# Expert weights in thirds among the loads of six attention rounds, and three stores moved behind a row transfer

## The chip, the cores and the metric

The kernel runs on one core of a Trainium2 chip. The engines named here are TensorE (PE, with its weight loads PEld), VectorE (DVE), ScalarE (ACT), GpSimd (POOL) and SyncE (SP), which computes nothing and issues most of the DMA transfers. Transfers that SP issues go through one queue, over 16 DMA engines (called the rings in the text). The metric is the device time of one execution in microseconds (us); smaller is better.

## The reference

One decoder layer on 8 sequences of 256 tokens with 256 channels, 16 heads of 16 channels. Three blocks follow each other, each with a layer norm ahead of it and its input added behind it: self-attention (normed and rotated queries and keys), cross-attention over 77 context rows with a two-layer network behind it, and a mixture of 8 experts of which each token takes two.

```python
x = x + _L0_attn_ref(_layernorm(x), w_qkv, w_proj, b_proj, q_gamma, q_beta, k_gamma, k_beta)
x = x + _L0_xattn_ref(_layernorm(x), ctx_768, Wq, bq, Wk, bk, Wv, bv, W1, b1, W2, b2)
x = x + _L0_ffn_ref(_layernorm(x), wg, w1, w3, w2)

# inside _L0_attn_ref, by head
attn = softmax(einsum('bqhd,bkhd->bhqk', q * D ** -0.5, k))
out = einsum('bhqk,bkhd->bqhd', attn, v)

# inside _L0_ffn_ref, for the two experts that a token takes
h1, h3 = x @ w1[e].T, x @ w3[e].T
y = (silu(h1) * h3) @ w2[e].T
```

## The kernel before

The program is written by hand, engine by engine; each engine runs its instructions in the order of the code and waits on semaphores. It has four stages: projections of all 8 sequences, 8 self-attention rounds (one sequence each, rounds 0 to 7), 8 cross-attention rounds, and 39 blocks of 128 routed rows through the experts. Rounds 0, 1, 6 and 7 are written out, rounds 2 to 5 are two passes of a loop of two rounds (class `Round`; `rounds`).

Queries and keys are kept in DRAM as bfloat16 terms (`qk_terms`) and loaded as stacks of 96 rows for a head (`qst`, `kst`, two buffers, one for even and one for odd rounds). A round's 16 heads are loaded in four quarters of four heads: `load(r, part)` issues two transfers of 192 KB, `qst` and then `kst` (L571). `load(r, part)` first waits until the exponents of the same quarter two rounds before are computed (semaphore `A["st"]`), because it writes over that buffer.

TensorE works on three rounds at once. In round r it computes the exponents of r (`pe_exponents`, L582), the scores of r + 1 from head slot 5 on and the first five scores of r + 2 (`pe_score`, L452). A score needs the quarter of its slot; slot 0 of r + 2 is the first to need quarter 0 of r + 2, and it stands behind the exponents of slot 11. VectorE takes the largest score of each row (`dve_max`, L462). After slot 15 it splits the maxima into three terms (`dve_split_max`, the last step is L531), TensorE turns them (`pe_max_rows`, L542), ScalarE copies them out (`mT`, L552), and SP sends them in three transfers of 8 KB behind the query stack (`sp_max_rows`, L557). The exponents of the next round need them. Beside it run the output projection, the residual (L1380) and, two rounds later, the cross-attention's query projection, whose three terms (`q2T`) SP stores to DRAM in three transfers of together 768 KB (`store_queries`, L563).

The experts' weights lie in one tensor, `moe`, of 8 experts with 12 KB in each partition (1.5 MB an expert). They are loaded into the memory that the projections used (`early`); the first four fit there as soon as the projections are over. SP loads one whole expert in each of rounds 2 to 5 (`load_expert`, L717), and the other four in cross rounds 2 to 5. TensorE waits for all of them once, ahead of the expert blocks.

SP's order in a round r of 2 to 5 is: quarter 3 of r + 1, the residual rows of r (L713), a whole expert, quarter 0 and quarter 1 of r + 2, the query stores of r - 2, the turned maxima of r + 1, quarter 2 of r + 2, and the store of the residual of r - 1 (L721). In rounds 6 and 7 the quarters are replaced by halves of the cross-attention's stacks (`load_cross`). The lines that set this order before the change:

```python
residual(r)
if r.pair is not None:
    load_expert(r.count(1, -2))
...
if r.at(2):
    load(r.at(2), 0)
    load(r.at(2), 1)
...
if r.at(-2):
    store_queries(r.at(-2))
sp_max_rows(sp, *((A, r.at(1)) if r.at(1) else (C, Round(0))))
```

Of the kernel before, what the change touches and what calls it, by code (L numbers as in the profile page):

```python
# [38 lines left out]
E = 8  # L39
# [14 lines left out]
GROUPS = H // GROUP  # L54
HALF = H // 2
LOADS = 16 * 2
STORES = 16 * (len(Q_STORES) + len(K_STORES))

SETS = [range(first, min(first + 3, H)) for first in range(0, H, 3)]
# [115 lines left out]
def decoder_layer(nc, t, out):  # L175
    ctx = ExitStack()
    with ctx:
# [16 lines left out]
        early = sb("early", [P, E * 3 * 2 * HID])  # L194
# [196 lines left out]
        c_moe = sem("c_moe")  # L391
# [261 lines left out]
        def _(sp):  # L653
# [20 lines left out]
            def load(r, part):  # L674
                wait(sp, A["st"], r.count(H, (part + 1) * GROUP - 2 * H))
                load_stacks(sp, r, slice(part * GROUP, (part + 1) * GROUP), qk_terms[r.count(1)][0],
                            qk_terms[r.count(1)][1], kst, A["stack"][r.side][part])
# [33 lines left out]
            def residual(r):  # L711
                wait(sp, a_x1, r.count(1, -1))
                sp.dma_start(resid[r.side][:], t["x"][:, bass.ds(r.count(TT), TT), :]  # L713
                             ).then_inc(a_res[r.side], 16)

            def load_expert(e):
                sp.dma_start(moe[:, bass.ds(e, 1), :], t["moe"][:, bass.ds(e, 1), :]).then_inc(c_moe, 16)  # L717

            def store_residual(r):
                sp.wait_ge(a_x1, r.count(1, 1))  # L720
                sp.dma_start(x1_dram[r.count(1)], x_new[r.side][:]).then_inc(a_x1st[r.side], 16)  # L721

            def store_queries(r):
                sp.wait_ge(a_q2t, r.count(1, 1))
                store_parts(sp, q2_terms[r.count(1)], q2T[r.side], Q_STORES, a_q2st[r.side])

            def load_cross(r, half):
                wait(sp, C["st"], r.count(UNITS, (half + 1) * UNITS // 2 - 2 * UNITS))
                load_stacks(sp, r, slice(half * HALF, (half + 1) * HALF), q2_terms[r.count(1)],
                            k2_terms[:, :, r.count(1), :], k2st, C["stack"][r.side][half])  # L730

            def self_round(r):
                if r.last:
                    sp.wait_ge(A["st"], H * (NB - 1))
                    load_cross(Round(0), 1)
                elif not r.first:
                    load(r.at(1), 3)
                residual(r)
                if r.pair is not None:
                    load_expert(r.count(1, -2))  # L740
                if r.opening:
                    sp.wait_ge(p_store[r.own], STORES * (NB // 2))
                    if r.own == 1:
                        sp.wait_ge(p_vsb, NB)
                if r.at(2):
                    load(r.at(2), 0)
                    load(r.at(2), 1)
                elif r.at(1):
                    for i in range(2):
                        sp.wait_ge(a_q2st[i], 2 * 16 * len(Q_STORES))  # L750
                    sp.wait_ge(A["st"], H * (NB - 2) + HALF)
                    load_cross(Round(0), 0)
                else:
                    sp.wait_ge(A["st"], H * (NB - 1) + HALF)
                    load_cross(Round(1), 0)
                if r.first:
                    store_terms(Round(NB - 1))
                if r.at(-2):
                    store_queries(r.at(-2))
                sp_max_rows(sp, *((A, r.at(1)) if r.at(1) else (C, Round(0))))  # L760
                if r.at(2):
                    load(r.at(2), 2)
                if r.at(-1):
                    store_residual(r.at(-1))
            rounds(sp, self_round)


# [889 lines left out]
        def _(pe):  # L1657
# [362 lines left out]

            pe_values(pe, C, Round(NB - 1), GROUPS - 1)

            pe.wait_ge(c_moe, 16 * E)
            pe.wait_ge(C["max"], len(SETS) * NB)
            pe.wait_ge(C["mT"], NB)
            pe.wait_ge(C["exp"], UNITS * NB)
# [177 lines left out]
```

## Time and profile before

| | us |
|---|---|
| median of the 3 runs shown | 718.35 (715.93 to 721.93) |
| the profiled execution's own time | 721.17 |
| its span, first to last instruction | 719.4 |
| PE busy in the span | 610.2 (85%) |
| DVE busy | 383.3 (53%) |
| ACT busy | 300.9 (42%) |
| POOL busy | 210.5 (29%) |
| mean granted TensorE clock | 0.901 of full speed |

The profile is one execution. Busy time of an engine says how much it did; what an engine waited for is told by its timeline, where the idle time before an instruction stands in brackets with what ended it. The chain of waits goes back from the last instruction through what released each step. The granted clock is a share of 2.4 GHz: 1.00 is the upper of its two levels, 0.50 the lower one (1.2 GHz); a value between is a mean over a stretch. A transfer has a time on SP's queue, in which SP issues it, and a time from issue to landing.

### The profile page before, as it was taken

To read this page: it belongs to the slowest core of one execution; us is meant where nothing else is said; L and a number is where in the kernel's file an instruction comes from. 1 tells how busy PE (TensorE), PEld (TensorE's weight loads), DVE (VectorE), ACT (ScalarE), POOL (GpSimd) and SP (SyncE) were. 2 spreads that over 40 slices of the span, in tenths; PEclk is the share of its full clock that TensorE was granted. 3 is DMA by queue.
4 is the path that set the end of the run, shared out by engine and by line. 5 is a ranking of instruction groups with operands and counts; after the bars stand their busy time and mean duration, and the time that the engine had idled before them with its cause. 6 is when DMAs were issued, how large, how long until landed. Compare 5 with 4: busy or idle time off the path is not lost.

```text
span 719.4 us, 13309 instructions
## 1 busy us (share of the span) xinstructions
PE 610.2 (85%) x3594; PEld 398.8 (55%) x3595; DVE 383.3 (53%) x1044; ACT 300.9 (42%) x599; POOL 210.5 (29%) x420
## 2 busy tenths in 40 slices
PE   5998468889887887777898887779989999999994
PEld 4776434446554554455565655455645666666663
DVE  5589998877786754432766666313442222222221
ACT  3698636456665663423433433223312222222220
POOL 1533321221122220210334433313333332222233
PEclk9999979998998997576878887789999999999998
DMA  8559685376666544525666321112342322222220
GB/s 316 176 137 268 197 232 176 104 206 220 168 211 195 148 119 124 127 59 170 190 210 212 102 71 53 46 45 39 68 114 48 51 40 44 45 39 38 45 30 10
DMA packets 87827, 88.03 MB, mean 122 GB/s; under 512 B 21393, under 2 KB 73361, under 8 KB 86241
## 3 DMA queue, kind: packets, MB, share of 16 engines
q1 hardware_dynamic: 80048, 78.34, 37.3%
q0 software_dynamic: 7152, 8.55, 7.0%
q10 hardware_dynamic: 576, 0.54, 0.2%
q8 instruction: 23, 0.38, 0.2%
q14 instruction: 28, 0.22, 0.1%
HBM read 51.03 MB, written 36.90 MB: 122 GB/s over the span
## 4 chain that ended last, share of the span: by engine, by line
PE 47%; DMA 13%; issue 12%; DVE 10%; POOL 5%; SPq 4%; ACT 4%; DVEq 3%; POOLq 2%; ACTq 0%
PE bank L2050 14%; PE bank L2069 7%; DMA kst<-qk_terms 6%; PE bank L1913 4%; PE bank L615 3%; DVE maxes L462 2%; POOL routed L920 2%; PE bank L1925 2%; PE bank L452 2%; PE bank L1794 2%; PE bank L582 2%; PE bank L2059 2%; DMA out<-kst,tokens 2%; DVEq L1319 1%; PE bank L1674 1%
## 5 line engine op out<-in xcount | busy, mean ns | idle before, releaser
L2050 PE MATMUL bank<-early,kst 128*128 x312 | 146.3, 613 | 8.3 <-DVE wp L1613 5.3
L2050 PEld LDWEIGHTS bank<-early,kst 128*128 128x128 f32 x312 | 60.6, 197 | 71.0 <-issue 69.3
L462 DVE TENSOR_REDUCE maxes<-bank 128x2 f32<-128x512 f32 x128 | 80.8, 680 | 15.5 <-PE bank L452 15.1
L595 ACT ACTIVATE probs<-bank 128x512 f32<-128x512 f32 x128 | 71.8, 597 | 37.1 <-PE bank L582 25.4
L2069 PE MATMUL bank<-early,kst 128*128 x312 | 75.5, 386 | 0.1
L452 PE MATMUL bank<-kst,qst 96*128 96x256 bf16 x256 | 50.0, 297 | 29.6 <-DVE maxes L462 12.4
L949 POOL DMA_INDIRECT out<-kst,tokens x39 | 61.2, 1569 | 38.7 <-issue 37.8
L1218 ACT ACTIVATE kst<-bank 128x512 f32<-128x512 f32 x39 | 23.3, 597 | 106.0 <-PE bank L2050 101.8
L2069 PEld LDWEIGHTS bank<-early,kst 128*128 128x128 f32 x312 | 57.4, 194 | 7.0 <-issue 0.5
L582 PE MATMUL bank<-qst,kst 99*128 99x256 bf16 x256 | 47.9, 291 | 6.0 <-ACT probs L595 5.2
L452 PEld LDWEIGHTS bank<-kst,qst 96*128 96x128 bf16 x256 | 22.6, 103 | 48.7 <-issue 36.7
L493 DVE TENSOR_REDUCE maxes<-bank 128x6 f32<-128x462 f32 (+1 forms) x48 | 26.1, 576 | 41.7 <-PE bank L482 41.6
L1223 ACT COPY kst<-bank 128x512 f32<-128x512 f32 x39 | 22.8, 586 | 60.0 <-PE bank L2059 60.0
L1613 DVE SCALAR_TENSOR_TENSOR wq<-kst,bank 128x512 f32<-128x512 f32 x19 | 14.2, 748 | 59.1 <-PE bank L2050 57.0
L514 ACT ACTIVATE probs<-bank 77x512 f32<-77x512 f32 x64 | 34.3, 586 | 25.2 <-PE bank L503 21.0
L1619 DVE COPY kst<-bank 128x256 f32<-128x256 f32 x39 | 16.6, 424 | 52.0 <-PE bank L2069 41.6
L864 POOL TENSOR_TENSOR early<-early 128x256 f32<-128x256 f32 x32 | 28.3, 905 | 42.1 <-ACT early L996 42.1
L615 PE MATMUL bank<-probs,v2pad 77*32 77x256 f32 x256 | 26.4, 492 | 16.8 <-DMA v2pad<-v_dram 16.0
L1613 DVE SCALAR_TENSOR_TENSOR wp<-kst,bank 128x512 f32<-128x512 f32 x20 | 15.0, 748 | 46.3 <-PE bank L2050 43.8
L946 POOL TENSOR_TENSOR tokens<-q2T,zero 128x1 int32<-128x1 int32 x39 | 7.1, 181 | 107.4 <-DVE kst L1619 76.3
L615 PE MATMUL bank<-probs,early 128*32 128x256 f32 x512 | 38.4, 424 | 0.0
L920 POOL DMA_INDIRECT routed<-rows,pos x32 | 31.9, 997 | 19.9 <-issue 19.9
(190 smaller groups left out, 1074.2 us busy)
## 6 DMA issues: line engine op xcount, KB each, us to landing
early<-in_moe SPq DMA_DIRECT2D x8, 1536.0 KB, 9.7
qk_terms<-early SPq DMA_DIRECT2D x16, 384.0 KB, 4.0
qst<-q_terms SPq DMA_DIRECT2D x16, 384.0 KB, 4.0
kst<-routed SPq DMA_DIRECT2D x39, 132.5 KB, 2.1
qst<-qk_terms SPq DMA_DIRECT2D x24, 192.0 KB, 3.4
kst<-qk_terms SPq DMA_DIRECT2D x24, 192.0 KB, 4.8
qk_terms<-early SPq DMA_DIRECT2D x16, 256.0 KB, 3.8
q_terms<-q2T SPq DMA_DIRECT2D x8, 384.0 KB, 2.9
```

What stands on the lines that cost most here:

```text
L452: last = nc.tensor.matmul(bank[SCORE_BANKS[slot]][:, qt * keys:(qt + 1) * keys], qst[r.side][0:ROWS, slot, qt * P:(qt + 1) * P], kstk[r.si ...
L462: nc.vector.tensor_reduce(maxes[:, slot, :], bank[SCORE_BANKS[slot]][:, 0:TT * keys].rearrange("p (t k) -> p t k", t=TT), axis=X, op=ALU.m ...
L514: nc.scalar.activation(probs[0:M, g % 2, at:at + 2, 0:S], bank[2 + u % 2][0:M, :].rearrange("p (n s) -> p n s", n=2), ACT.Exp).then_inc(C[ ...
L582: last = nc.tensor.matmul(bank[2 + slot % 2][0:size, kt * S:(kt + 1) * S], kstk[r.side][0:AUG, slot, kt * P:kt * P + size], qst[r.side][0: ...
L595: nc.scalar.activation(probs[0:size, g % 2, slot % GROUP, 0:tiles * S], bank[2 + slot % 2][0:size, 0:tiles * S], ACT.Exp).then_inc(A["exp" ...
L615: last = nc.tensor.matmul(bank[4 + chunk][32 * j:32 * j + 32, half * S:(half + 1) * S], vp[r.side][0:size, kt, HEADS[g * GROUP + j], :], p ...
L920: nc.gpsimd.indirect_dma_start(out=routed, in_=rows3[r.side][:, tt, :], in_offset=None, out_offset=bass.IndirectOffsetOnAxis(ap=pos[r.side ...
L949: nc.gpsimd.indirect_dma_start(out=out, in_=result[r.side], in_offset=None, out_offset=bass.IndirectOffsetOnAxis(ap=tokens[:], axis=0), bo ...
L1613: nc.vector.scalar_tensor_tensor(hid[r.side], act1[r.side], gate[r.side], up_bank(r, 1)[:, :], ALU.mult, ALU.mult).then_inc(m_hid, 1)
L1913: last = nc.tensor.matmul(bank[6 + c // 2][:, (c % 2) * S:(c % 2 + 1) * S], w1[:, k, c * P:(c + 1) * P], attn2T[r.side][:, k, :], start=(k ...
L2050: last = nc.tensor.matmul(up_bank(r, i)[:, :], xsT[r.side][:, k, :], moe[:, bass.ds(expert, 1), at:at + HID].rearrange("p o n -> p (o n)") ...
L2069: last = nc.tensor.matmul(result_bank(r)[:, 0:D], hidT2[r.side][:, k, :], moe[:, bass.ds(expert, 1), at:at + D].rearrange("p o n -> p (o n)"),
```

## The change

One whole expert in each of rounds 2 to 5 becomes twelve parts of 1,024 words in each partition (512 KB, a third of an expert): in rounds 2 to 5 one part behind quarter 0 and one behind quarter 1, in rounds 6 and 7 two parts behind the first half of a cross-attention stack. The same bytes of the same four experts are loaded. The query stores move from before the turned maxima to the end of the round's list, behind quarter 2 and the residual's store. The wait ahead of the expert blocks counts 12 parts and 4 whole experts in place of 8 experts. The other engines' instructions are unchanged but for line numbers.

```diff
--- before.py
+++ after.py
@@ -54,6 +54,7 @@
 GROUPS = H // GROUP
 HALF = H // 2
 LOADS = 16 * 2
+PART = 2 * 512
 STORES = 16 * (len(Q_STORES) + len(K_STORES))
 
 SETS = [range(first, min(first + 3, H)) for first in range(0, H, 3)]
@@ -713,6 +714,10 @@
                 sp.dma_start(resid[r.side][:], t["x"][:, bass.ds(r.count(TT), TT), :]
                              ).then_inc(a_res[r.side], 16)
 
+            def load_experts_part(at):
+                words = bass.ds(at, PART)
+                sp.dma_start(early[:, words], t["moe"].rearrange("p e n -> p (e n)")[:, words]).then_inc(c_moe, 16)
+
             def load_expert(e):
                 sp.dma_start(moe[:, bass.ds(e, 1), :], t["moe"][:, bass.ds(e, 1), :]).then_inc(c_moe, 16)
 
@@ -736,32 +741,38 @@
                 elif not r.first:
                     load(r.at(1), 3)
                 residual(r)
-                if r.pair is not None:
-                    load_expert(r.count(1, -2))
                 if r.opening:
                     sp.wait_ge(p_store[r.own], STORES * (NB // 2))
                     if r.own == 1:
                         sp.wait_ge(p_vsb, NB)
                 if r.at(2):
                     load(r.at(2), 0)
+                    if not r.opening:
+                        load_experts_part(r.count(2 * PART, -4 * PART))
                     load(r.at(2), 1)
+                    if not r.opening:
+                        load_experts_part(r.count(2 * PART, -3 * PART))
                 elif r.at(1):
                     for i in range(2):
                         sp.wait_ge(a_q2st[i], 2 * 16 * len(Q_STORES))
                     sp.wait_ge(A["st"], H * (NB - 2) + HALF)
                     load_cross(Round(0), 0)
+                    load_experts_part(8 * PART)
+                    load_experts_part(9 * PART)
                 else:
                     sp.wait_ge(A["st"], H * (NB - 1) + HALF)
                     load_cross(Round(1), 0)
+                    load_experts_part(10 * PART)
+                    load_experts_part(11 * PART)
                 if r.first:
                     store_terms(Round(NB - 1))
-                if r.at(-2):
-                    store_queries(r.at(-2))
                 sp_max_rows(sp, *((A, r.at(1)) if r.at(1) else (C, Round(0))))
                 if r.at(2):
                     load(r.at(2), 2)
                 if r.at(-1):
                     store_residual(r.at(-1))
+                if r.at(-2):
+                    store_queries(r.at(-2))
             rounds(sp, self_round)
 
 
@@ -2020,7 +2031,7 @@
 
             pe_values(pe, C, Round(NB - 1), GROUPS - 1)
 
-            pe.wait_ge(c_moe, 16 * E)
+            pe.wait_ge(c_moe, 16 * (12 + E // 2))
             pe.wait_ge(C["max"], len(SETS) * NB)
             pe.wait_ge(C["mT"], NB)
             pe.wait_ge(C["exp"], UNITS * NB)
```

The first place is on SP, in the first round of the loop (rounds 2 and 4), from the residual rows on. `early<-in_moe` is the expert, `qst0` and `kst0` are quarter 0 of the round after next; an ISA row sets a transfer's address. Before:

```order
L713 DMA resid0<-in_x 128x512
L717 ISA
L717 DMA early<-in_moe 128x3072
L172 REGISTER_ALU
L571 ISA [waits a_st]
L571 DMA qst0<-qk_terms 96x1024
L571 ISA
L571 DMA kst0<-qk_terms 96x1024
```

And now:

```order
L714 DMA resid0<-in_x 128x512
L173 REGISTER_ALU
L572 ISA [waits a_st]
L572 DMA qst0<-qk_terms 96x1024
L572 ISA
L572 DMA kst0<-qk_terms 96x1024
L719 ISA
L719 DMA early<-in_moe 128x1024
```

Quarter 0 now stands directly behind the residual rows, and a third of an expert stands behind it.

The second place is on SP in the same round, at the turned maxima (`qst1<-mT`); `q2_terms<-q2T0` are the query stores. Before, they stood ahead of the maxima:

```order
L563 ISA [waits a_q2t]
L563 DMA q2_terms<-q2T0 128x6x256
L563 ISA
L563 DMA q2_terms<-q2T0 128x4x256
L563 ISA
L563 DMA q2_terms<-q2T0 128x2x256
L557 DMA qst1<-mT 1x16x256 [waits a_mT]
L557 DMA qst1<-mT 1x16x256 x2
```

Now a part of an expert stands ahead of the maxima, and behind them quarter 2, the residual's store (`x1_dram`) and then the first of the stores:

```order
L719 DMA early<-in_moe 128x1024
L558 DMA qst1<-mT 1x16x256 [waits a_mT]
L558 DMA qst1<-mT 1x16x256 x2
L173 REGISTER_ALU
L572 ISA [waits a_st]
L572 DMA qst0<-qk_terms 96x1024
L572 ISA
L572 DMA kst0<-qk_terms 96x1024
L725 REGISTER_ALU
L726 ISA [waits a_x1]
L726 DMA x1_dram<-x_new1 128x512
L564 ISA [waits a_q2t]
```

The maxima and quarter 2 moved ahead of the three stores; the stores now stand between them and the next round's quarter 3.

## Rows read from the trace of the kernel before

**Rows 1.** TensorE's timeline, waits in brackets: start, us, line, operation, idle before.
```profile
161.35 0.60 PE L452 MATMUL bank<-kst,qst 96*128 96x256 bf16 x2 [3.08 <-DMA kst<-qk_terms]
...
183.16 0.39 PE L452 MATMUL bank<-kst,qst 96*128 96x256 bf16 x2 [2.04 <-DMA kst<-qk_terms]
...
204.65 0.39 PE L452 MATMUL bank<-kst,qst 96*128 96x256 bf16 x2 [2.38 <-DMA kst<-qk_terms]
...
227.53 0.60 PE L452 MATMUL bank<-kst,qst 96*128 96x256 bf16 x2 [4.49 <-DMA kst<-qk_terms]
```

**Rows 2.** Chain of waits: start, us, step; first and last of four.
```profile
150.08 11.15 DMA kst<-qk_terms
...
215.26 12.16 DMA kst<-qk_terms
```

**Rows 3.** SP's timeline: start, us of issue, line, transfer; rounds 2 to 4.
```profile
142.31 1.77 SPq L557 DMA_DIRECT2D qst<-mT  x3
...
154.53 0.32 SPq L571 DMA_DIRECT2D kst<-qk_terms  x1
163.42 1.90 SPq L563 DMA_DIRECT2D q_terms<-q2T  x3
...
187.75 1.79 SPq L557 DMA_DIRECT2D qst<-mT  x3
...
192.50 0.33 SPq L571 DMA_DIRECT2D kst<-qk_terms  x1
...
193.67 0.37 SPq L717 DMA_DIRECT2D early<-in_moe  x1
...
194.82 0.51 SPq L571 DMA_DIRECT2D kst<-qk_terms  x1
```

**Rows 4.** Line L717 in rounds 2 to 5, four expert loads: issue to landing.
```profile
DMA to landing us min/median/max: 9.5/11.1/12.5
```

**Rows 5.** Line L571 at 124.9 to 126.9 (round 0), then 235.5 to 236.3 (round 6).
```profile
DMA to landing us min/median/max: 3.2/3.5/4.4
...
DMA to landing us min/median/max: 3.6/4.3/5.0
```

**Rows 6.** VectorE's timeline: the last step of splitting the maxima, rounds 1 and 2.
```profile
141.34 0.19 DVE L531 TENSOR_TENSOR mterms<-mrest,mterms 128x32 bf16<-128x32 f32 x1
...
160.05 0.19 DVE L531 TENSOR_TENSOR mterms<-mrest,mterms 128x32 bf16<-128x32 f32 x1
```

**Rows 7.** TensorE's timeline: turning the maxima at the ends of rounds 1 and 5.
```profile
141.59 0.28 PE L542 MATMUL bank<-ident,mterms 128*128 128x128 bf16 x2 [0.35 <-DVE mterms L531]
...
229.64 0.42 PE L542 MATMUL bank<-ident,mterms 128*128 128x128 bf16 x2
```

**Rows 8.** Busy time by stretch; behind POOL the granted clock, DMA share, GB/s.
```profile
144.00:233.50 89.50, 76.51 (x619) 45.70 (x618) 66.99 (x145) 52.33 (x107) 18.33 (x65) 0.89 0.69 201
141.53:160.24 18.71, 16.08 (x143) 9.60 (x143) 16.12 (x36) 11.51 (x23) 4.96 (x18) 1.00 0.69 194
...
233.50:270.90 37.40, 32.75 (x299) 20.37 (x298) 24.07 (x61) 25.21 (x52) 8.78 (x31) 0.94 0.50 135
```

**Rows 9.** Timelines of round 2: TensorE at three places, VectorE at slots 10 to 13.
```profile
146.61 0.60 PE L582 MATMUL bank<-qst,kst 99*128 99x256 bf16 x4
...
153.69 0.83 PE L452 MATMUL bank<-kst,qst 96*128 96x256 bf16 x4
...
157.88 0.39 PE L582 MATMUL bank<-qst,kst 99*128 99x256 bf16 x2
...
153.39 2.47 DVE L462 TENSOR_REDUCE maxes<-bank 128x2 f32<-128x512 f32 x4
```

**Rows 10.** Landing in rounds 2 to 5: query stores (L563), turned maxima (L557).
```profile
DMA to landing us min/median/max: 2.8/3.1/4.4
...
DMA to landing us min/median/max: 1.8/2.1/3.0
```

**Rows 11.** TensorE's timeline: the first exponents of cross round 0.
```profile
272.23 1.04 PE L503 MATMUL bank<-qst,k2st 99*77 99x256 bf16 x4 [0.97 <-DMA qst<-mT]
```

## The prediction

> **What bounds the kernel now.** I read the page's engine shares first, then the chain of waits, then TensorE's timeline for its idle times, and last SP's own timeline, because the chain crosses SP's queue. TensorE (PE) is busy 76.5 of the 89.5 us of self-attention rounds 2 to 5 [rows 8], so what can be gained there lies where it stands still, and that is for long at one place only: once in each of these rounds the first score of the round after next (L452) waits for a load of stacks, 3.08 + 2.04 + 2.38 + 4.49 = 12.0 us [rows 1]. The chain of waits names the same four loads, 11.15 us at the first and 12.16 us at the last from issue to landing [rows 2]. Each is the second half of a quarter-0 load, issued right behind a whole expert of 1.5 MB [rows 3], and that expert lands 9.5 to 12.5 us after its issue [rows 4]. With no expert ahead the same kind of load lands in 3.2 to 4.4 us, or 3.6 to 5.0 us behind a store and another quarter [rows 5]. So the expert makes quarter 0 late.
>
> What is next behind this wait? Round 2 shows it, because before its wait it ran undisturbed: from the end of one split of the maxima (141.34 + 0.19 = 141.53) to the end of the next (160.05 + 0.19 = 160.24) are **18.7 us** [rows 6]. In that stretch TensorE's granted clock is 1.00 (2.4 GHz), VectorE is busy 16.1 and PE 16.1 of 18.7 us, and the DMA rings 0.69 [rows 8]. The split that ends it comes after PE's last work ahead of the wait (157.88 + 0.39 = 158.27 [rows 9]), so a VectorE chain sets this length, not PE. From round to round, measured at the transposes of the maxima (L542), the four rounds take 229.64 - 141.59 = **88.05 us** [rows 7].
>
> **The change part by part.** *Expert out of the way of quarter 0.* Four rounds of 18.7 us are 74.8 us against 88.05: 13.2 us less. The same from the other side: without the four waits 88.05 - 12.0 = 76.1 remain, so the waits are 12.0 of it, and 1.2 us is all that the low clock after each wait (a mean of 0.89 in these rounds, against 1.00 in the undisturbed stretch [rows 8]) and the order of issue can have cost.
> The Trainium skill, "TensorE: Matmul & The Clock Gate", section "HAM oscillation — how this bites in real kernels", counts half of all time at the low clock as lost in a matmul kernel that waits for DMA again and again. By it the sum would be that of the clock rival below. The trace does not agree: what lies above 74.8 us besides the waits is 1.2 us, since the slow matmuls stand beside VectorE's chain.
>
> *Is quarter 0 early enough?* I count from the issue of the turned maxima (mT, L557), 142.31 for round 2 [rows 3]. PE wants quarter 0 at 158.27, that is at +16.0, and quarter 3 (slots 12, 13) at 153.69, at +11.4 [rows 9]. In round 4 SP issued the last half of quarter 3 at 192.50 - 187.75 = +4.75 and of quarter 0 at +7.07 [rows 3]. Now three query stores (1.90 us of SP for the three [rows 3]) stand before both, and one expert issue (0.37 us [rows 3]) goes from before quarter 0: about +6.7 and +8.6. Landing in 5.0 us puts quarter 0 at +13.6. If the following part (0.5 MB) and the stores slow it by what they move, at 201 GB/s per 0.69 of the rings = 291 GB/s [rows 8], 0.5 MB is 1.8 us: +15.4. Either is before +16.0: nothing is left of the wait.
>
> *Quarter 3 behind the stores.* Landing in 5.0 us it comes at +11.7 against +11.4; the stores are 0.75 MB, at 291 GB/s 2.7 us, and they land 2.8 to 4.4 us after issue [rows 10], so the last, issued at about +5, is through by about +9. Lower bound: nothing (+11.4 holds when the load finds the rings free as in round 0, 3.2 us). Upper bound: all 2.7 us on top, in rounds 3 to 6, 4 x 3.0 = 12 us. I take +11.5 to +12.5: PE waits 0.1 to 1.1 us, and VectorE, which takes slot 12 as the third of four from 153.39 on, at 154.6, 0.7 us after PE's 153.9 [rows 9], hides 0.7 of it. Cost 0 to 0.4 us in each of four rounds; I take 0.2 x 4 = **0.8 us**.
>
> *Stores behind the maxima.* The three rows of maxima go out up to 1.9 us earlier. In round 2 exponents begin at 146.61, +4.3 [rows 9]; the third row is issued by +1.8 [rows 3] and lands 1.8 to 3.0 us later [rows 10], so this is not waited for in an undisturbed round either: no gain counted. The stores are next asked for by ScalarE two rounds later, and by SP in round 6 ahead of a load that waits for slot 7's exponents anyhow, as quarter 1 does in round 2 (154.53, +12.2 [rows 3]), 3 us after the stores have landed: nothing; if that cover failed, SP would lose what is over +12.2.
>
> *Parts in the rounds.* Rounds 2 to 5 load two parts (1 MB) in place of 1.5 MB. The second part stands behind quarter 1 and is issued at about 155 (quarter 1 goes out at 154.53 [rows 3]), 6 us before the next maxima at 142.3 + 18.7; a third of the expert's 9.5 to 12.5 us is 3.2 to 4.2 us, so it is gone by then. Were it not, the maxima would land later by what is left of it. Rounds 6 and 7 load 1 MB more each: their rings are busy 0.50 of 37.4 us [rows 8], 18.7 us, and 2 MB at 291 GB/s add 7.2: 25.9 of 37.4. Hidden; uncovered they would cost 7.2. Behind them the first cross round waits 0.97 us for its maxima [rows 11], which now go out ahead of the stores; the stores (1.9 us of SP) now stand before that round's value load instead. Between -1.0 and +1.0: I take 0.
> The wait on the expert semaphore counts 16 transfers in place of 8, all long landed; the cross rounds' four whole experts are unchanged: nothing.
>
> **Sum:** -12.0 - 1.2 + 0.8 = **-12.4 us**. Against the profiled execution's own 721.17 us (span 719.4 and 1.8 around it) that is 708.8; the runs shown have a median of 718.35, 2.8 below that execution, so **706.0 us** is forecast.
>
> **The rivals.**
> *Quarter 3 takes the wait over.* Three stores of 0.75 MB now stand before it and its margin is about nothing (+11.7 against +11.4). Against it: these stores stood before the maxima and quarter 2 so far, and no wait followed. At the upper bound it gives 12 of 13.2 us back: 718.35 - 13.2 + 12 = **717**.
> *The wait shrinks by half only.* Quarter 0 now stands behind stores, quarter 3 and the residual, and a part follows close. If it landed 8 to 9 us after issue, at +17, about half of the 12.0 us and of the clock's cost stays: **712**. For it: the first half of quarter 0 already shares the rings. Against: +15.4 by the bound above.
> *Clock.* A mean clock of 0.89 over 89.5 us, of the levels 1.0 and 0.5, puts 0.22 x 89.5 = 19.7 us at 1.2 GHz [rows 8]. If PE set the length there, half of it, 9.8 us, would come back on top of the 12.0 of waits: 718.35 - 21.8 = **696.6**. Round 2, paced by VectorE, speaks against it.
> *Slower: the rings become the bound.* Place: rounds 2 to 5, with 18 transfers in place of 17. Rings are busy 0.69 x 89.5 / 4 = 15.4 us a round [rows 8]; 0.5 MB less is -1.8, so 13.6 of 18.7. To end over 1% slower these rounds must reach (88.05 + 7.2) / 4 = 23.8 us, ring time of 10 us more, 5 us for each part: from there it decides, and gives **726** or more. No row comes near.
> The Trainium skill, "DMA: Bandwidth & Descriptors", speaks for this rival: section "Bandwidth" asks for transfers of at least 1 MiB, and "Anatomy of one DMA — SWDGE (gpsimd) path" counts a fixed 2.0 us beside the bytes, measured on GpSimd's path. An estimate by it is 3.2 us for a part and 5.6 for an expert, 0.8 us more a round, and the forecast would be 3 us later if nothing hid it. In this trace transfers issued 0.5 us apart overlap [rows 3, 5].
>
> **How the numbers follow.** Forecast 0.66 (own range 703 to 710), quarter 3 0.12, half the wait 0.11, clock 0.07, slower 0.04. About 1% (7.2 us) is what a measurement of this kernel can tell from no change. Below 711.2 lie the forecast, the clock and some of the half case: 0.78; within 1% the rest of the half case and quarter 3: 0.18; slower 0.04. The range 701 to 713 leaves out the clock case (0.07) below, and quarter 3 and slower above in so far as they go to their ends (about 0.13).
>
> **What would show it.** In the profile after: L452's waits for stacks in rounds 2 to 5 gone or under 0.5 us each; quarter 0 landing 4 to 7 us after its issue; L542 to L542 18.5 to 19.3 us in these rounds; granted clock over 0.95 there; rounds 6 and 7 unchanged to 1 us. Wrong would be: a new wait at L452 for slot 12, of over 1 us, in rounds 3 to 6; a wait of L582 for the maxima's rows; rounds of 20 us or more with the rings above 0.9; or the cross rounds growing by as much as the self rounds lose.

## The result, and the profile after

The changed kernel takes 711.12 us, the median of 19 runs (707.42 to 718.26), beside 721.82 us for the kernel before (714.14 to 728.11, also 19 runs). The ratio is 0.9878, with a 95% interval of 0.9848 to 0.9907: 1.2% faster, 8.8 us. The forecast was 706.0 us in a range of 701 to 713: the time lies in the range, and a gain of over 1% was the likeliest case, but 12.4 us were expected and 8.8 to 10.7 us (ratio, medians) came. Of the 5.1 us between 706.0 and 711.12, 3.5 lie in the base: the forecast took off from 718.35, the median of three runs, and the kernel before now has 721.82. The profiled execution of the change took 712.62 us.

Its TensorE timeline has none of the four waits of [rows 1] left; the line is L453 now (the diff's first line moves all after it by one, and later ones by up to eleven). In rounds 2 to 5 one wait for stacks remains, and it is that of slot 12, for quarter 3:

```profile
174.87 0.61 PE L453 MATMUL bank<-kst,qst 96*128 96x256 bf16 x4 [0.73 <-DMA kst<-qk_terms]
```

Turning the maxima marks the ends of the rounds, as in [rows 7]; here at the ends of rounds 1, 2 and 5:

```profile
143.16 0.29 PE L543 MATMUL bank<-ident,mterms 128*128 128x128 bf16 x2 [0.39 <-DVE mterms L532]
...
161.87 0.29 PE L543 MATMUL bank<-ident,mterms 128*128 128x128 bf16 x2 [0.73 <-DVE mterms L532]
...
217.39 0.27 PE L543 MATMUL bank<-ident,mterms 128*128 128x128 bf16 x2 [0.21 <-DVE mterms L532]
```

The four rounds take 217.39 - 143.16 = 74.23 us, 13.8 us less than in the profile before, and round 2 takes 18.71 us. Busy time by stretch, with the columns of [rows 8] (rounds 2 to 5, round 2, rounds 6 and 7, the first cross-attention round, and the expert stage):

```profile
144.00:218.00 74.00, 69.56 (x604) 41.63 (x608) 64.46 (x141) 50.47 (x105) 18.25 (x64) 1.00 0.70 204
143.16:161.87 18.71, 17.30 (x151) 10.39 (x153) 16.13 (x36) 12.69 (x26) 4.82 (x18) 1.00 0.56 171
217.40:252.40 35.00, 31.03 (x298) 19.31 (x301) 25.78 (x61) 24.89 (x52) 8.39 (x31) 1.00 0.67 185
252.40:276.20 23.80, 13.60 (x122) 8.45 (x121) 11.38 (x32) 8.98 (x20) 4.04 (x20) 0.92 0.53 153
...
439.40:710.00 270.60, 247.13 (x925) 154.61 (x925) 73.59 (x291) 67.90 (x134) 84.40 (x113) 0.95 0.25 46
```

The granted clock in rounds 2 to 5 is 1.00 (2.4 GHz) throughout, against 0.89 before, and the rings stay at 0.70. Rounds 6 and 7 carry 2 MB of expert parts at 0.67 of the rings, 0.50 before, and are no longer for it.

SP's timeline in round 4, to be held against [rows 3] (L558 the turned maxima, L564 the query stores, L572 the quarters, L719 the expert parts):

```profile
181.45 2.39 SPq L558 DMA_DIRECT2D qst<-mT  x3
...
185.71 2.12 SPq L564 DMA_DIRECT2D q_terms<-q2T  x3
188.54 0.52 SPq L572 DMA_DIRECT2D qst<-qk_terms  x1
189.25 0.61 SPq L572 DMA_DIRECT2D kst<-qk_terms  x1
...
191.27 0.32 SPq L572 DMA_DIRECT2D kst<-qk_terms  x1
191.79 0.37 SPq L719 DMA_DIRECT2D early<-in_moe  x1
...
194.06 0.37 SPq L719 DMA_DIRECT2D early<-in_moe  x1
199.87 0.53 SPq L558 DMA_DIRECT2D qst<-mT  x1
```

From issue to landing of this round's quarter 3 (line L572 at 188.4 to 189.4), its quarter 0 (190.7 to 191.4) and its two parts (L719):

```profile
DMA to landing us min/median/max: 3.0/3.4/3.7
...
DMA to landing us min/median/max: 3.8/4.4/5.1
...
DMA to landing us min/median/max: 6.3/6.4/6.6
```

The last half of quarter 0 goes out 191.27 - 181.45 = 9.8 us after the maxima and has landed 5.1 us later at the latest, at +14.9; TensorE wanted it at +16.0 in round 2 of the kernel before.

What came back as a loss stands in the first cross-attention round. Ahead of its value load (L787) SP now issues the three stores:

```profile
253.61 1.78 SPq L558 DMA_DIRECT2D qst<-mT  x3
...
256.06 2.08 SPq L564 DMA_DIRECT2D q_terms<-q2T  x3
258.39 0.63 SPq L572 DMA_DIRECT2D qst<-q_terms  x1
...
259.78 0.60 SPq L787 DMA_DIRECT2D v2pad<-v_dram  x1
```

And TensorE, which no longer waits for the turned maxima there as in [rows 11], stands still at its first matmul with those values instead:

```profile
264.53 0.64 PE L616 MATMUL bank<-probs,v2pad 77*32 77x256 f32 x8 [3.37 <-issue]
```

In the profile before, SP's value load and the same matmul, which came without a wait:

```profile
272.61 0.49 SPq L776 DMA_DIRECT2D v2pad<-v_dram  x1
...
278.92 0.64 PE L615 MATMUL bank<-probs,v2pad 77*32 77x256 f32 x8
```

The chain of waits after the change has VectorE's last step ahead of it, and then nothing that it could name:

```profile
261.31 0.46 DVE attnT L644
261.77 2.76 issue
264.53 0.64 PE bank L616 x8
```

What that wait is for, the experiments tell.

### The profile page after: what moved, and what is told of

Read it like the earlier page. It is cut to its first block, busy times and chain, and to the rows that moved or that the text cites. A ratio compares the mean times of both kernels' runs of the same rounds, so it can differ in the third digit from the quotient of the medians.

```text
span 710.8 us, 13317 instructions
## 1 busy us (share of the span) xinstructions
PE 604.2 (85%) x3586; PEld 395.2 (56%) x3595; DVE 380.4 (54%) x1044; ACT 300.7 (42%) x599; POOL 209.9 (30%) x420
## 4 chain that ended last, share of the span: by engine, by line
PE 43%; DVE 15%; issue 14%; DMA 8%; DVEq 5%; POOL 5%; ACT 4%; SPq 3%; POOLq 2%; another core or an unknown queue 0%; ACTq 0%
PE bank L2061 15%; PE bank L2080 7%; DVE maxes L463 4%; PE bank L1924 3%; POOL routed L931 2%; PE bank L1936 2%; PE bank L616 2%; DMA out<-kst,tokens 2%; PE bank L1819 2%; PE bank L2070 2%; PE bank L453 2%; DMA resid<-x_dram 1%; DVEq L1330 1%; PE bank L1685 1%; DMA v2pad<-v_dram 1%
## 5 line engine op out<-in xcount | busy, mean ns | idle before, releaser
L2061 PEld LDWEIGHTS bank<-early,kst 128*128 128x128 f32 x312 | 61.1, 199 | 74.2 <-issue 72.5
L453 PE MATMUL bank<-kst,qst 96*128 96x256 bf16 x256 | 48.7, 285 | 18.9 <-DVE maxes L463 13.0
L583 PE MATMUL bank<-qst,kst 99*128 99x256 bf16 x256 | 45.8, 275 | 6.0 <-ACT probs L596 5.3
L453 PEld LDWEIGHTS bank<-kst,qst 96*128 96x128 bf16 x256 | 20.8, 100 | 39.5 <-issue 24.1
L421 POOL TENSOR_TENSOR newton<-rstd 128x2 f32<-128x2 f32 x48 | 9.6, 199 | 86.1 <-DVE rstd L441 81.5
```

What stands on the lines that cost most here:

```text
L453: last = nc.tensor.matmul(bank[SCORE_BANKS[slot]][:, qt * keys:(qt + 1) * keys], qst[r.side][0:ROWS, slot, qt * P:(qt + 1) * P], kstk[r.si ...
L583: last = nc.tensor.matmul(bank[2 + slot % 2][0:size, kt * S:(kt + 1) * S], kstk[r.side][0:AUG, slot, kt * P:kt * P + size], qst[r.side][0: ...
L2061: last = nc.tensor.matmul(up_bank(r, i)[:, :], xsT[r.side][:, k, :], moe[:, bass.ds(expert, 1), at:at + HID].rearrange("p o n -> p (o n)") ...
```

## The experiments

### One profile is not the kernel: the stages in several executions

The profiles were read by stages, each from its first to its last row of one kind: to the turning of the maxima at the end of round 1; from there the four rounds 2 to 5; rounds 6 and 7; the first cross-attention round; the other cross rounds up to the first expert matmul; and the expert stage to the end of the span. All in us; the last six rows are experiments told below.

| profile | span | start | rounds 2-5 | 6 | 7 | cross 0 | cross 1-7 | experts |
|---|---|---|---|---|---|---|---|---|
| before | 719.4 | 141.59 | 88.05 | 18.88 | 17.85 | 22.85 | 162.78 | 267.40 |
| f1_before_again | 708.9 | 141.78 | 82.42 | 18.36 | 16.61 | 21.36 | 160.83 | 267.54 |
| h3_before_look | 719.8 | 146.23 | 84.77 | 19.54 | 17.92 | 21.13 | 163.97 | 266.24 |
| h4_before_look | 720.7 | 143.50 | 85.00 | 18.99 | 17.91 | 22.92 | 165.54 | 266.84 |
| after | 710.8 | 143.16 | 74.23 | 18.27 | 16.75 | 23.78 | 163.22 | 271.39 |
| e4_change_again | 710.6 | 142.12 | 74.42 | 18.34 | 17.93 | 25.05 | 161.56 | 271.18 |
| f2_change_again | 712.2 | 143.46 | 75.10 | 18.29 | 17.98 | 25.94 | 163.21 | 268.22 |
| j2_change_again | 708.2 | 143.15 | 75.10 | 18.21 | 17.94 | 25.10 | 161.72 | 266.98 |
| e1_parts_only | 707.9 | 142.55 | 74.97 | 18.33 | 17.97 | 22.57 | 162.49 | 269.02 |
| e2_stores_only | 724.1 | 145.48 | 89.19 | 18.56 | 17.71 | 23.83 | 160.92 | 268.41 |
| e3_whole_behind | 708.1 | 143.11 | 75.21 | 18.21 | 17.94 | 24.97 | 160.92 | 267.74 |
| h1_last_stores_ahead | 706.4 | 142.01 | 75.80 | 18.19 | 16.56 | 23.04 | 162.47 | 268.33 |
| h2_last_stores_after_values | 702.5 | 141.88 | 74.54 | 18.21 | 17.97 | 20.32 | 161.54 | 268.04 |
| j1_after_values_again | 708.3 | 146.53 | 75.66 | 18.19 | 17.82 | 21.72 | 160.96 | 267.42 |

The means of the four profiles of the change less those of the four of before: start -0.3, rounds 2 to 5 -10.35 (74.71 less 85.06), round 6 -0.7, round 7 +0.1, cross round 0 +2.9 (24.97 less 22.07), the other cross rounds -0.85, experts +2.4; in sum -6.75, beside the timed 8.8. One profile of before weighs on this: its 710.77 us (span 708.9) lie below the lowest of all other executions of that kernel timed here (711.9); without it the sum is -9.5, with -11.2 in rounds 2 to 5.

### The two parts of the change apart

**e1_parts_only**: the thirds in their new places, the query stores left ahead of the turned maxima (against the change).

```diff
                 if r.first:
                     store_terms(Round(NB - 1))
+                if r.at(-2):
+                    store_queries(r.at(-2))
                 sp_max_rows(...)
...
-                if r.at(-2):
-                    store_queries(r.at(-2))
```

> Half of the change: the expert in thirds as in the change, the query stores left ahead of the turned maxima. Measured by the four rounds from the turning of the maxima at the end of round 1 to that at the end of round 5 (88.05 us before, 74.23 in the change). My theory: the thirds alone free quarter 0, so the rounds take 74 to 76 us and the ratio to before is 0.984 to 0.991, as the change's. Rival: the stores in front of the maxima and of quarter 2 are the next wait and the move is what lets the rounds get short; then 78 to 82 us, an idle time of PE before L582 or L452 of 1 to 2 us a round, ratio 0.990 to 0.996.

Measured: 709.82 us, ratio to before 0.9853 (0.9795 to 0.991). Rounds 2 to 5 take 74.97 us, as in the change. TensorE's waits for the maxima show that the order matters a little there, but the four rounds are no longer for it:

```profile
167.29 0.61 PE L583 MATMUL bank<-qst,kst 99*128 99x256 bf16 x4 [0.84 <-DMA qst<-mT]
...
186.19 0.61 PE L583 MATMUL bank<-qst,kst 99*128 99x256 bf16 x4 [0.83 <-DMA qst<-mT]
```

**e2_stores_only**: the stores moved behind the maxima, whole experts where they were, ahead of quarter 0.

```diff
+                if r.pair is not None:
+                    load_expert(r.count(1, -2))
...
                     load(r.at(2), 0)
-                    if not r.opening:
-                        load_experts_part(r.count(2 * PART, -4 * PART))
                     load(r.at(2), 1)
-                    if not r.opening:
-                        load_experts_part(r.count(2 * PART, -3 * PART))
```

(against the change; the parts in rounds 6 and 7 go too.)

> The other half: the query stores behind the maxima as in the change, the whole experts left ahead of quarter 0. My theory: the waits of L452 for quarter 0 stay, 10 to 14 us in all, the four rounds take 86 to 90 us, ratio 0.995 to 1.005. Rival: a part of the wait came from the stores (SP held up until the query terms are there, then 1.9 us of issue); then quarter 0 is issued 1 to 2 us earlier against PE, the waits sum to 4 to 8 us, the rounds take 80 to 84 us, ratio 0.989 to 0.995.

Measured: 725.52 us, ratio 1.0055 (1.0014 to 1.0097). All four waits are there, 2.71 + 3.60 + 4.37 + 2.44 = 13.1 us, and rounds 2 to 5 take 89.19 us:

```profile
164.88 0.39 PE L452 MATMUL bank<-kst,qst 96*128 96x256 bf16 x2 [2.71 <-DMA kst<-qk_terms]
...
187.47 0.61 PE L452 MATMUL bank<-kst,qst 96*128 96x256 bf16 x2 [3.60 <-DMA kst<-qk_terms]
...
211.16 0.61 PE L452 MATMUL bank<-kst,qst 96*128 96x256 bf16 x2 [4.37 <-DMA kst<-qk_terms]
...
233.04 0.39 PE L452 MATMUL bank<-kst,qst 96*128 96x256 bf16 x2 [2.44 <-DMA kst<-qk_terms]
```

So the whole gain is the experts', and the move of the stores alone gains nothing: by the ratio it costs 1 to 7 us. Its rounds 2 to 5 are longer than in all four profiles of before, and in the first cross-attention round it has the wait of the change at the first values, with no expert moved:

```profile
283.00 0.64 PE L615 MATMUL bank<-probs,v2pad 77*32 77x256 f32 x8 [1.91 <-issue]
```

**e3_whole_behind**: whole experts, but issued behind quarter 1; the stores as in the change. It tells the place of the transfer from its size (against the change; the parts in rounds 6 and 7 go too).

```diff
                     load(r.at(2), 0)
-                    if not r.opening:
-                        load_experts_part(r.count(2 * PART, -4 * PART))
                     load(r.at(2), 1)
-                    if not r.opening:
-                        load_experts_part(r.count(2 * PART, -3 * PART))
+                    if r.pair is not None:
+                        load_expert(r.count(1, -2))
```

> Place without size: a whole expert of 1.5 MB behind quarter 1 in rounds 2 to 5, none in rounds 6 and 7, stores as in the change. If only the place ahead of quarter 0 matters, the rounds take 74 to 77 us and the ratio is that of the change, 0.984 to 0.991. If the size matters too, the expert (9.5 to 12.5 us to landing, issued some 6 us before the maxima) makes the next maxima or quarter 2 late by 3 to 6 us a round: idle time at L582 or at slot 8 of L452, rounds of 84 to 92 us, ratio 0.995 to 1.005.

Measured: 712.21 us, ratio 0.9888 (0.9846 to 0.993), and 75.21 us for rounds 2 to 5: the same as with thirds. The place does it all, and the cut into thirds nothing that shows. The rival, that 1.5 MB behind quarter 1 would make the next maxima or quarter 2 late by 3 to 6 us a round, has fallen with it: the one wait for the maxima in these rounds is 0.66 us.

**e4_change_again**: the change itself, for a second profile beside these three.

> The changed kernel, unedited, for a second profile. In the first one the self rounds gave 13.8 us but the span only 8.6: the stage of the expert blocks (first L2061 to the end) took 271.4 us against 267.4 before, and the start 1.6 us more. If that is a matter of the single execution, this profile shows an expert stage elsewhere between 265 and 273 us. If the change itself costs it, it is 270 to 273 us again, with accumulating stores landing after 4.2 to 4.4 us in blocks 6 to 9, and 3.7 to 3.9 in the kernels that keep the whole expert.

Measured: 712.07 us, ratio 0.9845 (0.9773 to 0.9916). Rounds 2 to 5 repeat to 0.2 us, and so did the longer expert stage, 271.18 us.

### Where the missing microseconds are: the expert stage?

In the first two profiles of the change the expert stage was 4 us longer than before. VectorE takes an expert block's result only when the add of an earlier block to the output has landed. Its timeline in the change, and the chain of waits there (start, us, step; of the adds shown each takes 4.2 to 4.4 us, and three at the same place in the profile before 3.7 to 3.9):

```profile
530.68 0.42 DVE L1630 COPY kst<-bank 128x256 f32<-128x256 f32 x1 [3.29 <-DMA out<-kst,tokens]
...
536.45 0.43 DVE L1630 COPY kst<-bank 128x256 f32<-128x256 f32 x1 [3.44 <-DMA out<-kst,tokens]
...
542.06 0.42 DVE L1630 COPY kst<-bank 128x256 f32<-128x256 f32 x1 [3.37 <-DMA out<-kst,tokens]
```

```profile
526.24 4.42 DMA out<-kst,tokens
...
532.03 4.39 DMA out<-kst,tokens
...
537.76 4.21 DMA out<-kst,tokens
```

**f1_before_again** and **f2_change_again** are one profile more of either kernel; **g1_before_noadd** and **g2_change_noadd** take the adds away in each of the two: the stores write their rows, the sum over a token's two experts is left out, and the waits for the stores stay:

```diff
-                    bounds_check=TOKENS - 1, oob_is_err=False, compute_op=ALU.add).then_inc(m_added, 16)
+                    bounds_check=TOKENS - 1, oob_is_err=False).then_inc(m_added, 16)
```

> The kernel before, unedited, for a second profile by stage. Over the six profiles so far the stage of the expert blocks (first matmul of the first layer to the end) took 267.4 us before, 268.4 with the stores alone, 267.7 with whole experts behind quarter 1, 269.0 with the thirds alone, and 271.4 and 271.2 in the changed kernel. If that length is a matter of the single execution (whether TensorE waits 0.8 or 3.0 us for an accumulating store around block 13, and then runs at the low clock), this profile may show anything from 267 to 272. If the changed kernel itself loses 4 us there, it is 267 to 268.5 again. In both cases the four rounds take 87 to 90 us.

> The changed kernel a third time. Single execution: an expert stage anywhere from 267 to 272 us. Systematic: 271 to 271.5 once more. The four self rounds 74 to 75 us either way.

> The kernel before, with the 39 final stores writing their rows instead of adding them to what lies in DRAM (the sum over a token's two experts is left out). POOL waits for each of these stores before the next, so their landing, 3.8 to 4.5 us in blocks 5 to 14, sets when TensorE may go on there. If the read and add make the landing, it falls to 2 to 3 us, the wait of TensorE around block 13 goes and the expert stage is 262 to 266 us, ratio 0.993 to 0.998. If they cost nothing, 267 to 269 and a ratio of 1.

> The same edit in the changed kernel (the sum over a token's two experts is left out). The two kernels without the add are to be compared: if what the change gains in the self rounds (13.8 us) is partly given back at the accumulating stores, the difference between this pair is 12 to 15 us (0.980 to 0.983 of each other), with expert stages alike to 1 us. If the loss lies elsewhere or is a scatter of the runs, the pair differs as the originals do, by 8 to 10 us (0.986 to 0.989).

Measured: without the adds the kernel before takes 716.06 us and the change 707.41 us; their ratios to the plain kernel before (719.97 us, timed beside them) are 0.993 (0.9893 to 0.9968) and 0.9817 (0.9771 to 0.9863). Their expert stages are 265.58 and 264.94 us, alike. A store without the add lands after 2.3 to 3.9 us (median 2.4, g1), with it after 3.2 to 5.9 us (median 3.8, before; both at 500 to 600 us). But the two kernels are 8.65 us apart, as the plain ones are: had the change lost 4 us at the adds, taking the adds away would have given them back to it alone. It gave 3.9 us to the kernel before, and 2.6 to 4.7 us to the change, held against its medians in other runs (709.99 to 712.07). f2 had 268.22 us for its expert stage, and j2 later 266.98, as short as before. A length of 271 us is what two of the four profiles of the change show and none of the others (e1 comes next with 269.02), so these runs do not show that the change lengthens the stage; why the adds land later in some executions stays open. Ahead of the experts g1 and g2 repeat the two kernels: 83.76 and 75.04 us for rounds 2 to 5, 21.26 and 25.78 us for the first cross round.

f1 showed something else: its waits behind the experts are 2.10 + 1.09 + 2.09 + 2.22 = 7.5 us, not 12.0, and rounds 2 to 5 took 82.42 us, not the 87 to 90 expected. The second row is a wait for the turned maxima, which the first profile did not have.

```profile
160.56 0.39 PE L452 MATMUL bank<-kst,qst 96*128 96x256 bf16 x2 [2.10 <-DMA kst<-qk_terms]
168.90 0.61 PE L582 MATMUL bank<-qst,kst 99*128 99x256 bf16 x4 [1.12 <-DMA qst<-mT]
...
181.25 0.39 PE L452 MATMUL bank<-kst,qst 96*128 96x256 bf16 x2 [1.09 <-DMA kst<-qk_terms]
...
201.66 0.39 PE L452 MATMUL bank<-kst,qst 96*128 96x256 bf16 x2 [2.09 <-DMA kst<-qk_terms]
...
222.29 0.41 PE L452 MATMUL bank<-kst,qst 96*128 96x256 bf16 x2 [2.22 <-DMA kst<-qk_terms]
```

### How large the stall is, and what the stores cost

**h3_before_look** and **h4_before_look** are two profiles more of the kernel before, to tell which of the two sizes is usual.

> The kernel before, unchanged, for a further profile. Theory one: the stall behind the whole experts differs from execution to execution, and the 12.0 us of the first profile were on the long side: the four rounds take 82 to 86 us in place of 88.05 and the four waits add to 7 to 10 us. Theory two: 88.05 us is usual and the 82.4 us of the second profile were the exception: 87 to 89 us again, and 11 to 13 us of waits.

> The same kernel once more, with the same two expectations: 82 to 86 us for the four rounds and 7 to 10 us of waits by theory one, 87 to 89 us and 11 to 13 us by theory two. By either the time of the execution follows the length of these four rounds.

Measured: 84.77 and 85.00 us for rounds 2 to 5, and waits for quarter 0 of 2.40 + 0.38 + 2.10 + 3.41 = 8.3 and 2.52 + 2.75 + 1.66 + 1.94 = 8.9 us. So 88.05 and 12.0 us were the long end of four; why the stall differs from execution to execution stays open. Not borne out was that an execution's time follows these rounds: h4 took 722.51 us with 85.00 in them, 1.3 us more than the first profile with 88.05, since its other stages were longer.

**h1_last_stores_ahead** puts the three stores ahead of the maxima in the last self-attention round only:

```diff
+                if r.last:
+                    store_queries(r.at(-2))
                 sp_max_rows(...)
...
-                if r.at(-2):
+                if r.at(-2) and not r.last:
                     store_queries(r.at(-2))
```

> The change, but in the last self-attention round alone the three query-term stores stand ahead of the turned maxima again, as in the kernel before. Theory one: the first cross-attention round became longer because these stores now stand ahead of its value load (TensorE waited 3.4, 3.8 and 4.1 us at the first matmul with values in three profiles of the change, under 1.1 us where the stores were left ahead of the maxima). Then that wait is under 1.2 us, the wait for the turned maxima of this round comes back at 1.0 to 1.8 us, the first cross round takes 21.3 to 22.9 us in place of 23.8 to 25.9, and the time is 1 to 3 us below the change's, about 709. Theory two: that wait has another cause (the profile names no releaser for it). Then the first cross round stays at 23.8 to 25.9 us and the time at 711.

**h2_last_stores_after_values** moves them on instead, behind the value load of the first cross-attention round:

```diff
-                if r.at(-2):
+                if r.at(-2) and not r.last:
                     store_queries(r.at(-2))
...
                 if r.at(0):
                     load_values2(r)
+                if r.first:
+                    store_queries(Round(NB - 3))
```

> The change, but the three query-term stores that the last self-attention round issues are moved on, behind the value load and the residual load of the first cross-attention round. Theory one (the stores make the value load late): TensorE's wait at the first matmul with values is under 1.2 us, the wait for the turned maxima stays away too, the first cross round takes 20.5 to 22 us in place of 23.8 to 25.9, and the time is 2 to 4 us below the change's, about 708, the best of all. Theory two (another cause): 23.8 to 25.9 us there and 711 in all.

Measured: h1 709.85 us, ratio to before 0.9891 (0.9849 to 0.9933); h2 709.5 us, 0.9859 (0.9795 to 0.9924). TensorE's timeline at the first exponents and the first values of cross round 0, in h1:

```profile
259.18 0.60 PE L504 MATMUL bank<-qst,k2st 99*77 99x256 bf16 x4 [2.19 <-DMA qst<-mT]
...
265.11 0.64 PE L616 MATMUL bank<-probs,v2pad 77*32 77x256 f32 x8
```

And in h2:

```profile
262.83 0.64 PE L616 MATMUL bank<-probs,v2pad 77*32 77x256 f32 x8 [1.48 <-DVE attnT L644]
```

With the stores ahead of the maxima the value wait is gone and the maxima's is back (2.19 us, more than the 1.0 to 1.8 expected; the round took 23.04 us, 0.1 us above what was expected). With the stores behind both, neither wait is there: what remains is 1.48 us for VectorE, and the round takes 20.32 us, the shortest of all. So the wait that the profile put down to "issue" is for the value load, which the stores made late. The other runs fit: the wait is in every kernel with the stores ahead of that load (1.91 us in e2, 3.77 in e3, 3.02 in g2) and in none without, and in the four profiles of the change it ends 4.4 to 4.8 us after the load's issue, whenever that is. Expected was the best time of all, 2 to 4 us below the change; the round is the best, the time is not shown to be.

**j1_after_values_again** and **j2_change_again** ran h2's kernel and the change on one chip, to see how much of this shows in the time.

> The same kernel as h2_last_stores_after_values (the last three query-term stores behind the value load of the first cross-attention round), beside the change on the same chip. Theory one (the stores ahead of the value load cost the change about 3 us): its first cross round takes 20.3 to 22 us, and its median lies 2 to 4 us below the change's in these runs. Theory two (the loss there is hidden later, behind the adding stores of the expert stage): the round is as short, but the medians are within 1 us of one another.

> The change as it is, beside j1_after_values_again. Theory one: first cross round 23.8 to 25.9 us with a wait of 3.4 to 4.1 us at the first matmul with values, and a median 2 to 4 us above j1's. Theory two: the same round, and medians within 1 us. Of the expert stage, which was 268.2, 271.2 and 271.4 us long in three profiles of the change against 266.2 to 267.5 in four of the kernel before: 270 or more again would mean that the change lengthens it, 268 or less that it only scatters.

Measured: 710.22 us, ratio 0.982 (0.9765 to 0.9875), against 709.99 us, 0.9858 (0.9815 to 0.9901). The round is 21.72 us against 25.10, with 3.90 us of the value wait in j2:

```profile
267.06 1.08 PE L616 MATMUL bank<-probs,v2pad 77*32 77x256 f32 x8 [3.90 <-issue]
```

The 3.4 us of the round are seen in the profiles; in the medians the two kernels are within 1 us, and the ratios differ by 0.4% with intervals of 0.9 to 1.1%. Whether the 3 us reach the end is not settled by these runs. No kernel here is shown to beat the change.

## Why the prediction was right or wrong

**Cause and place: right.** The four waits of [rows 1] come from the expert ahead of quarter 0. e2, which leaves the experts there, keeps them all (13.1 us); e1 and e3, which move them, lose them, in whole experts as in thirds.

**Pace behind the wait: right.** Rounds 2 to 5 were put at 18.7 us each, VectorE's chain; they take 74.23 to 75.10 us in four profiles, 18.6 to 18.8 a round, at a granted clock of 1.00 in each. The clock's rival fell: all of the clock came back (0.89 to 1.00) and these rounds went no lower than the 74.8 us of the forecast by more than 0.6 us. The Trainium skill, "TensorE: Matmul & The Clock Gate", section "HAM oscillation — how this bites in real kernels", counts half the time at the low clock as lost. The trace after does not agree: it has that time back and is no shorter for it, since VectorE sets the length.

**Quarter 0's margin: right by a little.** It was put at +13.6 to +15.4 and is there at +14.9. One term in it was off: SP issues it at +9.8, not +8.6, as the maxima and stores took 2.39 and 2.12 us to issue and not 1.8 and 1.9, and quarter 3 went out more slowly too; the landing, 5.1 us at most, was the 5.0 us assumed.

**Quarter 3 behind the stores: right in size.** Put at +11.5 to +12.5 with 0.8 us in all; in round 4 it goes out at +7.8 and lands by +11.5, and in round 3, where the profile has its one wait of 0.73 us, TensorE takes it at 174.87, 12.2 us after those maxima went out at 162.68. One profile is not enough here either: in the four of the change these waits sum to 0.7, 0.4, 2.1 and 2.1 us, and one of 1.12 us (j2) passes the 1 us that was to be a sign of being wrong. The two profiles with more of it have the longer rounds, 75.10 us against 74.23 and 74.42. That is far from the 12 us of the rival, which fell, and the rival of half the wait fell with the four waits.

**The parts: landing mis-sized, no harm.** A part was put at 3.2 to 4.2 us, a third of an expert's time; it took 6.3 to 6.6 us in round 4. The second is through by 194.06 + 6.6 = 200.7 at the latest, and the next maxima go out at 199.87: it was not sure to be gone by then, as the forecast had it. No wait for the maxima of over 0.2 us follows. "Hidden" held for rounds 6 and 7 too: 18.3 and 17.65 us on average, 18.9 and 17.6 before, at 0.67 of the rings. Thirds of 0.5 MB (74.2 to 75.1 us for rounds 2 to 5) and whole experts of 1.5 MB in the second part's place (75.21, e3) come to the same. The Trainium skill, "DMA: Bandwidth & Descriptors", section "Bandwidth", asks for 1 MiB or more a transfer; at 0.70 of the rings these runs show no loss below that.

**The term of the waits, "-12.0 - 1.2": its 12.0 was mis-sized.** It came from one execution. The same kernel has 12.0, 7.5, 8.3 and 8.9 us of these waits in four profiles and 88.05, 82.42, 84.77 and 85.00 us for the rounds; the waits are 9.2 us on average, and the mean gain in these rounds is 10.35 us and not 13.2. Without their waits the four have 75.9 us on average, 1.2 above the 74.7 of the change: the 1.2 held. The working was right for the execution it was read from: that pair of profiles lost 13.8 us there. The forecast also counted nothing for the maxima going out earlier, since no exponents waited for them in the profile it read; f1, h3 and h4 have such waits, of 0.4 to 1.2 us each, but e1, which leaves the maxima behind the stores, has rounds as short as the change.

**"Stores behind the maxima ... between -1.0 and +1.0: I take 0": the step that failed.** The forecast saw that the stores would stand ahead of the value load of the first cross-attention round, and took it as no more than 1.0 us, set off by the maxima. It did not ask when that load is wanted. In the change TensorE takes the values 264.53 - 259.78 = 4.75 us after the load's issue, and VectorE had been through for 2.8 us. In four profiles of the change this wait is 3.4 to 4.1 us; four of before have none there without a named releaser, but 1.0 to 1.4 us for the maxima [rows 11], which are saved. The round went from 22.07 to 24.97 us on average, +2.9 where 0 was taken and +1.0 was the bound, and h1 and h2 show the reason. That all of it reaches the end of the program is not shown (j1, j2).

**Sum by what was measured.** In means of profiles: -10.35 in rounds 2 to 5, +2.9 in the first cross round, and -0.7 in round 6, together -8.1 us, beside the 8.8 us that the ratio gives. Of the 12.4 us forecast, 2.05 were lost to the size of the waits and 2.9 to the first cross round. The rest of the stages (start, cross rounds 1 to 7, experts) differ by up to 2.4 us either way, and by up to 4.7 us between executions of one kernel, which is why no verdict rests on them; that they cancel is not shown. **The slower rival** fell: the rings stayed at 0.70.

## What to carry to other kernels

A large transfer issued ahead of a small one that is wanted sooner can make the small one late, here by waits of 0.4 to 4.5 us a round; moving it behind the small one gave these back, whole or in pieces. A stall read from one execution is a sample: read it in several before it becomes a term of a sum. And an issue moved behind something has been moved ahead of something else: price it in each round where its neighbours differ, above all in the last one, where another stage's first loads stand next in the queue.

## What the runs showed that was not expected

The same stall behind the same transfer differs by 60% between executions (7.5 to 12.0 us), while the rounds without it repeat to 0.9 us (74.23 to 75.10). Three stores cost SP 1.9 us to issue in some places and 2.1 to 2.9 us in others (2.89 in round 4 of e1):

```profile
180.08 2.89 SPq L564 DMA_DIRECT2D q_terms<-q2T  x3
```

And a wait that the profile marks "issue" can be a wait for a DMA: the 3.4 to 4.1 us at the first matmul with values went away once that load was issued 257.35 - 253.81 = 3.5 us after the maxima (h2) and not 259.78 - 253.61 = 6.2.
